# DLRM tower on one core: the once-per-tile folds and far-field products issued by GpSimd instead of VectorE

## The chip, the cores and the metric

The kernel runs on one core of a Trainium2 chip. The metric is device time in microseconds (us) of one execution, the median of several runs. The profile names the engines PE (TensorE), PEld (TensorE's weight loads), DVE (VectorE), ACT (ScalarE), POOL (GpSimd) and SP (SyncE, which here only issues DMAs).

## The reference, cut to what matters

1024 samples look up one row of 32 values in each of 32 tables. Two layers of field products follow, each ending in 128 maps; both are summed over the 32 columns d, and a small network of matrix products stands behind. All of it is float32.

```python
e = jnp.stack([tbl_0[ids[:, 0]], ..., tbl_31[ids[:, 31]]], axis=1)   # 1024 x 32 fields x 32
x0 = prev = e
for W in (filter_0, filter_1):
    z = jnp.einsum('bhd,bmd->bhmd', x0, prev)        # every field with every map
    cur = relu(jnp.einsum('bpd,pn->bnd', z.reshape(b, h * m, d), W[0]))
    prev = cur; outs.append(cur)
h = jnp.concatenate([jnp.sum(jnp.concatenate(outs, axis=1), axis=-1), dense_ctx], axis=1)
y = relu(relu(h @ W_top1 + b_top1) @ W_top2 + b_top2) @ W_top3
```

## The kernel before, in words

**Tiles, blocks, steps.** 1024 samples are 8 tiles of 128. A block is one tile at 4 of the 32 columns, 512 values on each of 128 partitions, so a tile has 8 blocks and there are 64. Each engine runs a list of steps i; a step has 16 places q, and at each place the engine does what the tables `PE_AT`, `ACT_AT`, `DVE_AT` and `POOL_AT` (L48 to L52) put there. Steps -4 to 15 and 48 to 65 are written out one by one; steps 16 to 47 are a loop of 16 steps run twice (`run_steps`, L163; TensorE's loop has 4 steps), so that DVE, ACT and POOL jump back once, between step 31 and step 32. The work is a pipeline over blocks: in step i layer 2 multiplies blocks i and i-1, layer 1 prepares blocks i+1 to i+4, and sums of block i-2 are taken.

**Layer 1.** POOL gathers the rows of a tile with 32 indirect DMAs, four in each of eight steps (places 2, 6, 10, 13, L236). In the step where (i+4) is a multiple of 8, once per tile, the products of fields 16 apart are made: DVE multiplies 128x512 (`fifth_product`, place 1, L442), ACT rounds the product (place 7, L365), DVE subtracts to get the low part (`fifth_low`, place 10, L450). Each step DVE transposes a block (`turn_rows`, place 13, L460), SP writes it to memory and reads it back as `rot` and `base`; DVE multiplies pairs (L433), ACT rounds them (L328), POOL takes their low part, 128x1024 at a time (`pair_low`, places 7 and 10, L248), and PE sums the products. ACT takes the result to `cur` and `cur_h`, POOL makes the low part `cur_l` (place 3, L295).

**Layer 2.** In each place PE makes two groups of 3 matmuls: one that ACT scales by a field's value (L349) and one that DVE multiplies and adds into `chain` (L483). POOL folds ACT's half with a DMA (L254) and an addition (L262, places 0, 4, 8, 12) into `scaled_sum`, from which DVE's chain starts. PE may reuse a bank when DVE's chain or ACT's scaling of one to three groups before is done (`groups_done`, L620). DVE halves the four chains of a block in two operations (`halve_chains`, L495, places 8 and 2: `chain` twice as input, `halves` out), joins them (L503, place 5) and adds the rectified block to `run2` (L514 for a tile's first block, L517 otherwise, place 14).

**Sums over a tile.** Layer 1's `run1`: POOL adds each block's `cur` (L306, place 14). After a tile's eighth block DVE folds `run1` 4 to 2 to 1 (L543 128x256, L545 128x128) and clears it (L535, place 15, steps with (i+1) mod 8 = 7); POOL waits for the clearing (`cleared1`) before the next tile. Layer 2's `run2` is folded by the same two lines in place 14 of the steps with (i-2) mod 8 = 7.

Each engine works through its list in order; every `wait_ge` stops all that stands behind it on that engine. Two lines that say what a sentence can't:

```python
return n - (3 if place in (0, 2) else 1 if place in (1, QUARTERS - 1) else 2)      # groups_done
wait_count(pe, chained, GROUP * groups_done(n, GROUPS * d + g))                   # chained_group
```

Of the kernel before, what the change touches and what calls it, by code (L numbers as in the profile page):

```python
# [29 lines left out]
P = 128  # L30
# [19 lines left out]
DVE_AT = {"halve": (8, 2), "join": 5, "sum": 14, "multiply_2": (3, 4, 6, 7), "fifth_4": 1,  # L50
          "fifth_low_4": 10, "turn_4": 13, "fold": 15}
POOL_AT = {"sum": 0, "cur_low_1": 3, "pair_low_2": (7, 10), "cur_sum_1": 14, "gather": (2, 6, 10, 13)}  # L52
# [10 lines left out]
def build_program(nc, ids, tables, w1a, w1b, w2, identity, dense, wt1, wt1d, b1, wt2, b2, wt3, turned, out):  # L63
    with ExitStack() as ctx:
# [3 lines left out]
        def sem(name):  # L68
            return ctx.enter_context(nc.semaphore(name))
# [83 lines left out]
        halved1, halved2, cleared1 = sem("halved1"), sem("halved2"), sem("cleared1")  # L153
# [5 lines left out]
        def has(i, inner, ahead):  # L159

            return inner or 0 <= i + ahead < BLOCKS

# [64 lines left out]
        def _(pool):  # L227
# [23 lines left out]

            def fold_scaled(k, d):

                pool.dma_start(scaled[:, d, 0:2, :], scaled[:, d, 2:4, :], accum_op=ALU.add  # L254
                               ).then_inc(folded_in[d % 2], 16)
# [9 lines left out]
            def step(i, r, inner):  # L265
# [11 lines left out]
                for q in range(QUARTERS):  # L277
# [20 lines left out]
                    if q == POOL_AT["cur_sum_1"] and has(i, inner, 1):  # L298

                        if (r + 1) % PER_TILE == 0:  # L300
                            tiles = (i - r) // PER_TILE + (r + 1) // PER_TILE if inner else (i + 1) // PER_TILE
                            pool.wait_ge(cleared1, tiles + 1)
                        wait_count(pool, cur_summed, i + 1)
                        pool.wait_ge(cur_ready, i + 2)
                        run = run1[:].rearrange("p d b -> p (d b)")
                        pool.tensor_tensor(run, run, cur[:, 1 - r % 2], ALU.add).then_inc(cur_summed, 1)  # L306
# [102 lines left out]
        def _(dve):  # L409
            dve.memset(last_hl[64:P].bitcast(F32), 0.0).then_inc(last_padded, 1)  # L410
            dve.memset(run1[:], 0.0).then_inc(cleared1, 1)
# [23 lines left out]
            def fifth_product(i, r, inner):  # L435

                if has(i, inner, 4) and (r + 4) % PER_TILE == 0:
                    tile4 = (r + 4) // PER_TILE
                    dve.wait_ge(gathered[tile4 % 2], (i - r) * F + 16 * F * (tile4 // 2 + 1) if inner
                                else 16 * F * (tile4 // 2 + 1))  # L440
                    wait_count(dve, fifth_lo, tiles_before(i, r, inner, 4))
                    dve.tensor_tensor(fifth[:], rows[:, tile4 % 2, 0:HALF_F, :], rows[:, tile4 % 2, HALF_F:F, :],  # L442
                                      ALU.mult).then_inc(fifth_made, 1)

            def fifth_low(i, r, inner):

                if has(i, inner, 4) and (r + 4) % PER_TILE == 0:
                    tile4 = (r + 4) // PER_TILE
                    dve.wait_ge(fifth_hi, tiles_before(i, r, inner, 4) + 1)
                    dve.tensor_tensor(rows[:, tile4 % 2, F + HALF_F:2 * F, :].bitcast(F32R), fifth[:],  # L450
                                      rows[:, tile4 % 2, F:F + HALF_F, :], ALU.subtract).then_inc(fifth_lo, 1)
# [53 lines left out]
            def sum_layer2(i, r, inner):  # L505
# [13 lines left out]
                if (r - 2) % PER_TILE == PER_TILE - 1:  # L519
                    dve.wait_ge(out2_summed, i - 1)  # L520
                    t = tiles_before(i, r, inner, -2)
                    features = feat2_rows[:, t, :] if isinstance(t, int) \
                        else feat2_rows[:, bass.ds(t, 1), :].rearrange("p a n -> p (a n)")
                    fold(t, features, run2, halved2, folded2)

            def fold_layer1(i, r, inner):

                if has(i, inner, 1) and (r + 1) % PER_TILE == PER_TILE - 1:
                    dve.wait_ge(cur_summed, i + 2)
                    t = tiles_before(i, r, inner, 1)  # L530
                    cols = bass.ds((i - r) * (P // PER_TILE) + P * ((r + 1) // PER_TILE), P) if inner \
                        else slice(P * t, P * t + P)
                    fold(t, feat1[:, cols], run1, halved1, folded1)
                    dve.wait_ge(folded1, t + 1)
                    dve.memset(run1[:], 0.0).then_inc(cleared1, 1)  # L535

            def tiles_before(i, r, inner, ahead):

                return (i - r) // PER_TILE + (r + ahead) // PER_TILE if inner else (i + ahead) // PER_TILE

            def fold(t, features, run, halved, folded):

                dve.tensor_tensor(run[:, 0:2, :], run[:, 0:2, :], run[:, 2:4, :], ALU.add).then_inc(halved, 1)  # L543
                dve.wait_ge(halved, t + 1)
                dve.tensor_tensor(features, run[:, 0, :], run[:, 1, :], ALU.add).then_inc(folded, 1)  # L545

            def step(i, r, inner):
                for q in range(QUARTERS):
# [4 lines left out]
                    if q == DVE_AT["fifth_4"]:  # L553
                        fifth_product(i, r, inner)
                    if q == DVE_AT["fifth_low_4"]:
                        fifth_low(i, r, inner)
# [205 lines left out]
```

## Time and profile before

| | |
|---|---|
| median of 3 runs | 1744.23 us (1743.28 to 1744.66) |
| the profiled execution, its own time | 1748.27 us |
| its span on the core | 1745.3 us |
| TensorE's mean granted clock | 0.996 |
| busy share PE / DVE / ACT / POOL | 95% / 88% / 78% / 76% |

The span runs from the first to the last instruction of the program. A group row gives an instruction's line, engine, shape and count, then busy us and mean ns, then the idle time of the engine just before them with what ended it. A timeline row gives the start in us from the span's beginning, the length in us, the instruction, and in brackets the idle time before it with its releaser; "issue" there is time in which the engine waited for nothing that the profile shows. Matmuls overlap, and the end of one is modelled: the time between starts says more than the busy share.

### The profile page before, as it was taken

To read this page: it belongs to the slowest core of one execution; us is meant where nothing else is said; L and a number is where in the kernel's file an instruction comes from. 1 tells how busy PE (TensorE), PEld (TensorE's weight loads), DVE (VectorE), ACT (ScalarE), POOL (GpSimd) and SP (SyncE) were. 2 spreads that over 40 slices of the span, in tenths; PEclk is the share of its full clock that TensorE was granted. 3 is DMA by queue.
4 is the path that set the end of the run, shared out by engine and by line. 5 is a ranking of instruction groups with operands and counts; after the bars stand their busy time and mean duration, and the time that the engine had idled before them with its cause. 6 is when DMAs were issued, how large, how long until landed. Compare 5 with 4: busy or idle time off the path is not lost.

```text
span 1745.3 us, 32809 instructions
## 1 busy us (share of the span) xinstructions
PE 1651.5 (95%) x7080; PEld 1321.4 (76%) x7080; DVE 1531.1 (88%) x4742; ACT 1365.3 (78%) x4502; POOL 1333.7 (76%) x1036
## 2 busy tenths in 40 slices
PE   0299999999999999999999999999999999999998
PEld 0268788887887788788877888888888878888863
DVE  1249999999999999999989999999999999899884
ACT  1298888888888888888868888888888888888850
POOL 7688888888887888888878888878888876666530
PEclk9999999999999999999999999999999999999999
DMA  3467666776676667767756766776677666766430
GB/s 105 138 146 162 156 139 156 159 161 133 155 161 156 132 155 163 159 133 158 163 119 157 162 136 154 160 160 133 157 162 160 134 154 154 162 130 156 85 73 0
DMA packets 131701, 248.76 MB, mean 143 GB/s; under 512 B 24129, under 2 KB 53057, under 8 KB 131426
## 3 DMA queue, kind: packets, MB, share of 16 engines
q0 software_dynamic: 45056, 138.44, 43.5%
q1 hardware_dynamic: 86498, 109.02, 19.9%
q14 instruction: 136, 1.11, 0.2%
q8 instruction: 11, 0.18, 0.0%
HBM read 100.57 MB, written 12.59 MB: 65 GB/s over the span
## 4 chain that ended last, share of the span: by engine, by line
PE 91%; DVE 2%; POOL 2%; issue 1%; ACT 1%; DMA 1%; SPq 0%; DVEq 0%; ACTq 0%
PE bank L591 30%; PE bank L592 29%; PE bank L593 29%; POOL rows L236 2%; DVE chain L483 1%; ACT work L349 1%; PE bank L667 1%; PE bank L611 1%; DVE run L517 1%; DVE run L543 0%; PE bank L659 0%; PE bank L657 0%; PE bank L658 0%; DMA base<-turned 0%; POOL pair_lo L248 0%
## 5 line engine op out<-in xcount | busy, mean ns | idle before, releaser
L349 ACT ACTIVATE work<-bank,x_rows 128x128 f32<-128x128 f32 x4096 | 1150.0, 389 | 250.4 <-PE bank L593 243.3
L483 DVE SCALAR_TENSOR_TENSOR chain<-bank,x_rows,chain 128x128 f32<-128x128 f32 x3072 | 850.1, 342 | 56.1 <-PE bank L593 47.4
L591 PE MATMUL bank<-w_h,cur_h 128*128 128x512 f32 x2048 | 807.9, 394 | 13.4 <-DVE chain L483 10.1
L592 PE MATMUL bank<-w_h,cur_l 128*128 128x512 f32 x2048 | 798.8, 390 | 0.0
L593 PE MATMUL bank<-w_l,cur_h 128*128 128x512 f32 x2048 | 798.5, 390 | 0.0
L591 PEld LDWEIGHTS bank<-w_h,cur_h 128*128 128x128 f32 x2048 | 384.9, 188 | 126.3 <-DVE chain L483 38.8
L593 PEld LDWEIGHTS bank<-w_l,cur_h 128*128 128x128 f32 x2048 | 385.0, 188 | 81.2
L592 PEld LDWEIGHTS bank<-w_h,cur_l 128*128 128x128 f32 x2048 | 385.3, 188 | 76.0
L262 POOL TENSOR_TENSOR scaled_sum<-work 128x512 f32<-128x512 f32 x256 | 341.1, 1332 | 72.8 <-ACT work L349 64.5
L248 POOL TENSOR_TENSOR pair_lo<-pair_z,pair_hi 128x1024 fp32r<-128x1024 f32 x128 | 328.9, 2570 | 63.6 <-ACT pair_hi L328 36.9
L483 DVE SCALAR_TENSOR_TENSOR chain<-bank,x_rows,scaled_sum 128x128 f32<-128x128 f32 x1024 | 286.1, 342 | 62.6 <-PE bank L593 58.0
L236 POOL DMA_INDIRECT rows<-tbl,ids_now x256 | 272.5, 1064 | 70.1 <-issue 65.2
L254 POOL DMA_DIRECT2D work<-work x256 | 236.9, 926 | 0.0
L295 POOL TENSOR_TENSOR cur_l<-cur,cur_h 128x512 fp32r<-128x512 f32 x64 | 105.8, 1652 | 149.1 <-ACT cur_h L381 78.9
L433 DVE TENSOR_TENSOR pair_z<-rot,bank 128x512 f32<-128x512 f32 x256 | 172.8, 677 | 22.2 <-ACT bank L361 14.5
L591 PE MATMUL bank<-pair_hi,w_h 128*128 128x512 f32 x256 | 101.7, 397 | 75.6 <-POOL pair_lo L248 75.6
L328 ACT ACTIVATE pair_hi<-pair_z 128x1024 fp32r<-128x1024 f32 x128 | 137.5, 1075 | 6.2 <-DVE pair_z L433 4.8
L591 PEld LDWEIGHTS bank<-pair_hi,w_h 128*128 128x128 f32 x256 | 48.9, 191 | 86.8 <-issue 76.0
L592 PE MATMUL bank<-pair_hi,w_l 128*128 128x512 f32 x256 | 101.1, 395 | 0.0
L593 PE MATMUL bank<-pair_lo,w_h 128*128 128x512 f32 x256 | 100.9, 394 | 0.0
L495 DVE TENSOR_TENSOR halves<-chain 128x512 f32<-128x512 f32 x128 | 94.2, 736 | 0.0
L306 POOL TENSOR_TENSOR run<-run,cur 128x512 f32<-128x512 f32 x64 | 89.1, 1393 | 0.0
(54 smaller groups left out, 590.0 us busy)
## 6 DMA issues: line engine op xcount, KB each, us to landing
work<-work POOLq DMA_DIRECT2D x256, 512.0 KB, 4.9
rot<-turned SPq DMA_DIRECT2D x256, 256.0 KB, 4.7
base<-turned SPq DMA_DIRECT2D x64, 256.0 KB, 4.6
turned<-columns SPq DMA_DIRECT2D x256, 32.0 KB
last_hl<-turned SPq DMA_DIRECT2D x128, 64.0 KB, 4.3
rows<-tbl,ids_now POOLq DMA_INDIRECT x256, 4.3
turned<-columns SPq DMA_DIRECT2D x256, 16.0 KB
work<-w SPq DMA_DIRECT2D x1, 2048.0 KB, 9.3
```

The costliest lines, as they stand in the source:

```text
L236: pool.indirect_dma_start(rows[:, parity, f, :], None, tables[f], bass.IndirectOffsetOnAxis(ids_now[:, parity, f:f + 1], 0)).then_inc(gath ...
L248: pool.tensor_tensor(pair_lo[:, 2 * g:2 * g + 2, :], pair_z[:, 2 * g:2 * g + 2, :], pair_hi[:, 2 * g:2 * g + 2, :].bitcast(F32), ALU.subtr ...
L254: pool.dma_start(scaled[:, d, 0:2, :], scaled[:, d, 2:4, :], accum_op=ALU.add).then_inc(folded_in[d % 2], 16)
L262: pool.tensor_tensor(scaled_sum[:, d, :], scaled[:, d, 0, :], scaled[:, d, 1, :], ALU.add).then_inc(scaled_summed, 1)
L295: pool.tensor_tensor(cur_l[:, (r + 1) % 4].rearrange("p d b -> p (d b)"), cur[:, 1 - r % 2], cur_h[:, (r + 1) % 4].rearrange("p d b -> p ( ...
L328: act.activation(pair_hi[:, 2 * g:2 * g + 2, :], pair_z[:, 2 * g:2 * g + 2, :], ACT.Copy).then_inc(pair_hi_ready, 1)
L349: mul = act.activation(scaled[:, d, g, N * j:N * j + N], bank[:, U_SCALED[q], N * j:N * j + N], ACT.Copy, scale=x_rows[:, r % 8, f, d:d + 1])
L433: dve.tensor_tensor(pair_z[:, a, :], rot[:, (r + ahead) % 2, a, :], bank[:, BASE, :], ALU.mult).then_inc(paired, 1)
L483: dve.scalar_tensor_tensor(chain[:, d, j, :], bank[:, U_CHAINED[GROUPS * d + g], N * j:N * j + N], x_rows[:, slot % 8, GROUP * (GROUPS + g ...
L591: pe.matmul(acc, wh, hi, start=start, stop=False)
L592: pe.matmul(acc, wl, hi, start=False, stop=False)
L593: return pe.matmul(acc, wh, lo, start=False, stop=stop)
```

## The change

It moves work between the lists of DVE and POOL and shifts one place; what is computed stays the same.

- Both folds are POOL's: `run1` in place 15 of the same step as before, behind POOL's own last addition; `run2` in place 1 of the step after. The fold of the last tile's `run2` stays with DVE.
- The far fields' product goes to POOL, place 1 of the same step, and its low part to POOL, place 11. For the first tile both stay with DVE, ahead of the loop. DVE's transposition of a tile's first block goes from place 13 to place 15.
- `run1` is not cleared. POOL adds nothing in place 14 for a tile's first block and adds the first two blocks' `cur` to each other for its second (`cur_summed` then rises by 2); that addition waits for the fold of the tile before. The semaphore `cleared1` goes.
- The halving of a block's last two chains goes from place 2 to place 1.

```diff
--- before.py
+++ after.py
@@ -47,9 +47,9 @@
 
 PE_AT = {"pairs_2": (12, 13, 14, 15, 15)}
 ACT_AT = {"cur_1": 1, "cur_high_1": 2, "pair_high_2": (6, 9), "fifth_high_4": 7, "rows_4": 12, "base_3": 14}
-DVE_AT = {"halve": (8, 2), "join": 5, "sum": 14, "multiply_2": (3, 4, 6, 7), "fifth_4": 1,
-          "fifth_low_4": 10, "turn_4": 13, "fold": 15}
-POOL_AT = {"sum": 0, "cur_low_1": 3, "pair_low_2": (7, 10), "cur_sum_1": 14, "gather": (2, 6, 10, 13)}
+DVE_AT = {"halve": (8, 1), "join": 5, "sum": 14, "multiply_2": (3, 4, 6, 7), "turn_4": 13, "first_turn_4": 15}
+POOL_AT = {"sum": 0, "cur_low_1": 3, "pair_low_2": (7, 10), "cur_sum_1": 14, "gather": (2, 6, 10, 13),
+           "fold2": 1, "fifth_4": 1, "fifth_low_4": 11, "fold1_1": 15}
 TURNED = 3 * F
 HALF_F = F // 2
 
@@ -150,7 +150,7 @@
         out2_made, out2_summed = sem("out2_made"), sem("out2_summed")
         rows_turned, feat2_ready = sem("rows_turned"), sem("feat2_ready")
         folded1, folded2 = sem("folded1"), sem("folded2")
-        halved1, halved2, cleared1 = sem("halved1"), sem("halved2"), sem("cleared1")
+        halved1, halved2 = sem("halved1"), sem("halved2")
         top_in, bias_in = sem("top_in"), sem("bias_in")
         top_made, top_act, top_dve, y_out = sem("top_made"), sem("top_act"), sem("top_dve"), sem("y_out")
 
@@ -159,6 +159,10 @@
         def has(i, inner, ahead):
 
             return inner or 0 <= i + ahead < BLOCKS
+
+        def tiles_before(i, r, inner, ahead):
+
+            return (i - r) // PER_TILE + (r + ahead) // PER_TILE if inner else (i + ahead) // PER_TILE
 
         def run_steps(engine, step, unroll, first, last):
 
@@ -248,6 +252,48 @@
                     pool.tensor_tensor(pair_lo[:, 2 * g:2 * g + 2, :], pair_z[:, 2 * g:2 * g + 2, :],
                                        pair_hi[:, 2 * g:2 * g + 2, :].bitcast(F32), ALU.subtract
                                        ).then_inc(pair_lo_ready[g], 1)
+
+            def fifth_product(i, r, inner):
+
+                if has(i, inner, 4) and (r + 4) % PER_TILE == 0 and (inner or i > -4):
+                    tile4 = (r + 4) // PER_TILE
+                    pool.wait_ge(gathered[tile4 % 2], (i - r) * F + 16 * F * (tile4 // 2 + 1) if inner
+                                else 16 * F * (tile4 // 2 + 1))
+                    wait_count(pool, fifth_lo, tiles_before(i, r, inner, 4))
+                    pool.tensor_tensor(fifth[:], rows[:, tile4 % 2, 0:HALF_F, :], rows[:, tile4 % 2, HALF_F:F, :],
+                                      ALU.mult).then_inc(fifth_made, 1)
+
+            def fifth_low(i, r, inner):
+
+                if has(i, inner, 4) and (r + 4) % PER_TILE == 0 and (inner or i > -4):
+                    tile4 = (r + 4) // PER_TILE
+                    pool.wait_ge(fifth_hi, tiles_before(i, r, inner, 4) + 1)
+                    pool.tensor_tensor(rows[:, tile4 % 2, F + HALF_F:2 * F, :].bitcast(F32R), fifth[:],
+                                      rows[:, tile4 % 2, F:F + HALF_F, :], ALU.subtract).then_inc(fifth_lo, 1)
+
+            def fold(t, features, run, halved, folded):
+
+                pool.tensor_tensor(run[:, 0:2, :], run[:, 0:2, :], run[:, 2:4, :], ALU.add).then_inc(halved, 1)
+                pool.wait_ge(halved, t + 1)
+                pool.tensor_tensor(features, run[:, 0, :], run[:, 1, :], ALU.add).then_inc(folded, 1)
+
+            def fold_layer1(i, r, inner):
+
+                if has(i, inner, 1) and (r + 1) % PER_TILE == PER_TILE - 1:
+                    pool.wait_ge(cur_summed, i + 2)
+                    t = tiles_before(i, r, inner, 1)
+                    cols = bass.ds((i - r) * (P // PER_TILE) + P * ((r + 1) // PER_TILE), P) if inner \
+                        else slice(P * t, P * t + P)
+                    fold(t, feat1[:, cols], run1, halved1, folded1)
+
+            def fold_layer2(i, r, inner):
+
+                if has(i, inner, -3) and (r - 3) % PER_TILE == PER_TILE - 1:
+                    pool.wait_ge(out2_summed, i - 2)
+                    t = tiles_before(i, r, inner, -3)
+                    features = feat2_rows[:, t, :] if isinstance(t, int) \
+                        else feat2_rows[:, bass.ds(t, 1), :].rearrange("p a n -> p (a n)")
+                    fold(t, features, run2, halved2, folded2)
 
             def fold_scaled(k, d):
 
@@ -297,13 +343,23 @@
                                            ).then_inc(cur_lo_ready, 1)
                     if q == POOL_AT["cur_sum_1"] and has(i, inner, 1):
 
-                        if (r + 1) % PER_TILE == 0:
-                            tiles = (i - r) // PER_TILE + (r + 1) // PER_TILE if inner else (i + 1) // PER_TILE
-                            pool.wait_ge(cleared1, tiles + 1)
-                        wait_count(pool, cur_summed, i + 1)
-                        pool.wait_ge(cur_ready, i + 2)
-                        run = run1[:].rearrange("p d b -> p (d b)")
-                        pool.tensor_tensor(run, run, cur[:, 1 - r % 2], ALU.add).then_inc(cur_summed, 1)
+                        run, place = run1[:].rearrange("p d b -> p (d b)"), (r + 1) % PER_TILE
+                        if place == 1:
+                            wait_count(pool, folded1, tiles_before(i, r, inner, 1))
+                            pool.wait_ge(cur_ready, i + 2)
+                            pool.tensor_tensor(run, cur[:, r % 2], cur[:, 1 - r % 2], ALU.add).then_inc(cur_summed, 2)
+                        elif place:
+                            pool.wait_ge(cur_summed, i + 1)
+                            pool.wait_ge(cur_ready, i + 2)
+                            pool.tensor_tensor(run, run, cur[:, 1 - r % 2], ALU.add).then_inc(cur_summed, 1)
+                    if q == POOL_AT["fold1_1"]:
+                        fold_layer1(i, r, inner)
+                    if q == POOL_AT["fold2"]:
+                        fold_layer2(i, r, inner)
+                    if q == POOL_AT["fifth_4"]:
+                        fifth_product(i, r, inner)
+                    if q == POOL_AT["fifth_low_4"]:
+                        fifth_low(i, r, inner)
                     for n in range(4):
                         if POOL_AT["gather"][n] == q and fetch:
                             gather(4 * group + n, parity)
@@ -408,7 +464,6 @@
         @block.vector
         def _(dve):
             dve.memset(last_hl[64:P].bitcast(F32), 0.0).then_inc(last_padded, 1)
-            dve.memset(run1[:], 0.0).then_inc(cleared1, 1)
             dve.wait_ge(w1_in, 32)
             dve.tensor_tensor(w1a_raw, w1a_raw, w1b_raw, ALU.add).then_inc(w1_summed, 1)
             dve.wait_ge(w1_hi, 2)
@@ -432,23 +487,13 @@
                     wait_count(dve, pair_used, 3 * (i + ahead - 1) + a // 2 + 1)
                     dve.tensor_tensor(pair_z[:, a, :], rot[:, (r + ahead) % 2, a, :], bank[:, BASE, :], ALU.mult).then_inc(paired, 1)
 
-            def fifth_product(i, r, inner):
-
-                if has(i, inner, 4) and (r + 4) % PER_TILE == 0:
...
+            def first_fifth():
+
+                dve.wait_ge(gathered[0], 16 * F)
+                dve.tensor_tensor(fifth[:], rows[:, 0, 0:HALF_F, :], rows[:, 0, HALF_F:F, :], ALU.mult).then_inc(fifth_made, 1)
+                dve.wait_ge(fifth_hi, 1)
+                dve.tensor_tensor(rows[:, 0, F + HALF_F:2 * F, :].bitcast(F32R), fifth[:],
+                                  rows[:, 0, F:F + HALF_F, :], ALU.subtract).then_inc(fifth_lo, 1)
 
             def turn_rows(i, r, inner):
 
@@ -516,33 +561,12 @@
                     dve.wait_ge(out2_summed, i - 2)
                     dve.scalar_tensor_tensor(flat_run, source, 0.0, flat_run, ALU.max, ALU.add
                                              ).then_inc(out2_summed, 1)
-                if (r - 2) % PER_TILE == PER_TILE - 1:
-                    dve.wait_ge(out2_summed, i - 1)
-                    t = tiles_before(i, r, inner, -2)
-                    features = feat2_rows[:, t, :] if isinstance(t, int) \
-                        else feat2_rows[:, bass.ds(t, 1), :].rearrange("p a n -> p (a n)")
-                    fold(t, features, run2, halved2, folded2)
-
-            def fold_layer1(i, r, inner):
-
-                if has(i, inner, 1) and (r + 1) % PER_TILE == PER_TILE - 1:
-                    dve.wait_ge(cur_summed, i + 2)
...
+                if not inner and i == BLOCKS + 1:
+                    dve.wait_ge(out2_summed, BLOCKS)
+                    dve.tensor_tensor(run2[:, 0:2, :], run2[:, 0:2, :], run2[:, 2:4, :], ALU.add).then_inc(halved2, 1)
+                    dve.wait_ge(halved2, TILES)
+                    dve.tensor_tensor(feat2_rows[:, TILES - 1, :], run2[:, 0, :], run2[:, 1, :], ALU.add
+                                      ).then_inc(folded2, 1)
 
             def step(i, r, inner):
                 for q in range(QUARTERS):
@@ -550,11 +574,9 @@
                         chain_group(i, r, inner, q // GROUPS, q % GROUPS)
                     if q == DVE_AT["halve"][0]:
                         halve_chains(i, inner, 0)
-                    if q == DVE_AT["fifth_4"]:
-                        fifth_product(i, r, inner)
-                    if q == DVE_AT["fifth_low_4"]:
-                        fifth_low(i, r, inner)
-                    if q == DVE_AT["turn_4"]:
+                    if not inner and i == -4 and q == 1:
+                        first_fifth()
+                    if q == DVE_AT["first_turn_4" if (r + 4) % PER_TILE == 0 else "turn_4"]:
                         turn_rows(i, r, inner)
                     for a in range(4):
                         if q == DVE_AT["multiply_2"][a]:
@@ -565,8 +587,6 @@
                         join_chains(i, inner)
                     if q == DVE_AT["sum"]:
                         sum_layer2(i, r, inner)
-                    if q == DVE_AT["fold"]:
-                        fold_layer1(i, r, inner)
 
             run_steps(dve, step, 16, 16, 48)
```

## Rows read from the trace of the kernel before

**Rows 1.** The page: the span, and each engine's busy time, share and instructions.

```profile
span 1745.3 us, 32809 instructions
PE 1651.5 (95%) x7080; PEld 1321.4 (76%) x7080; DVE 1531.1 (88%) x4742; ACT 1365.3 (78%) x4502; POOL 1333.7 (76%) x1036
```

**Rows 2.** Timeline, PE: L611, each step's last matmul (steps 19, 20, 21; 27, 28; 31, 32, 33, 34).

```profile
581.10 0.39 PE L611 MATMUL bank<-last_hl,w_e 128*128 128x512 f32 x1
607.24 0.39 PE L611 MATMUL bank<-last_hl,w_e 128*128 128x512 f32 x1
632.10 0.39 PE L611 MATMUL bank<-last_hl,w_e 128*128 128x512 f32 x1
...
782.51 0.39 PE L611 MATMUL bank<-last_hl,w_e 128*128 128x512 f32 x1
807.61 0.39 PE L611 MATMUL bank<-last_hl,w_e 128*128 128x512 f32 x1
...
882.27 0.39 PE L611 MATMUL bank<-last_hl,w_e 128*128 128x512 f32 x1
913.26 0.39 PE L611 MATMUL bank<-last_hl,w_e 128*128 128x512 f32 x1
938.09 0.39 PE L611 MATMUL bank<-last_hl,w_e 128*128 128x512 f32 x1
964.07 0.39 PE L611 MATMUL bank<-last_hl,w_e 128*128 128x512 f32 x1
```

**Rows 3.** Timeline, DVE: step 20 with the far product, then steps 21, 24, 28 and 33.

```profile
585.39 0.68 DVE L442 TENSOR_TENSOR fifth<-rows 128x512 f32<-128x512 f32 x1
...
587.02 1.70 DVE L495 TENSOR_TENSOR halves<-chain 128x512 f32<-128x512 f32 x1
...
612.87 0.68 DVE L495 TENSOR_TENSOR halves<-chain 128x512 f32<-128x512 f32 x1
...
659.33 0.48 DVE L535 MEMSET run<- 128x512 f32 x1 [0.17 <-DVE feat L545]
...
788.44 0.68 DVE L495 TENSOR_TENSOR halves<-chain 128x512 f32<-128x512 f32 x1
...
938.36 1.45 DVE L543 TENSOR_TENSOR run<-run 128x256 f32<-128x256 f32 x1
```

**Rows 4.** Timeline, POOL: steps 19 to 21 and 34.

```profile
578.38 1.06 POOL L236 DMA_INDIRECT rows<-tbl,ids_now  x1 [0.31 <-DVE columns L460]
...
582.96 0.92 POOL L254 DMA_DIRECT2D work<-work  x1
...
586.89 1.29 POOL L295 TENSOR_TENSOR cur_l<-cur,cur_h 128x512 fp32r<-128x512 f32 x1 [1.63 <-ACT cur_h L381]
...
613.02 1.69 POOL L295 TENSOR_TENSOR cur_l<-cur,cur_h 128x512 fp32r<-128x512 f32 x1 [1.88 <-ACT cur_h L381]
...
938.25 1.29 POOL L262 TENSOR_TENSOR scaled_sum<-work 128x512 f32<-128x512 f32 x1 [0.48 <-ACT work L349]
```

**Rows 5.** By tile and line: duration min/median/max in ns, first and last start.

```profile
L517 DVE SCALAR_TENSOR_TENSOR run<-out,run x56: 676/1628/1902, 178.3 to 1714.1; 128x512 f32<-128x512 f32 x56
L543 DVE TENSOR_TENSOR run<-run x16: 424/680/1464, 256.7 to 1714.8; 128x256 f32<-128x256 f32 x16
```

**Rows 6.** Timeline, DVE: the first chain operations after the jump back.

```profile
885.92 0.61 DVE L483 SCALAR_TENSOR_TENSOR chain<-bank,x_rows,scaled_sum 128x128 f32<-128x128 f32 x2 [2.37 <-PE bank L593]
890.05 0.61 DVE L483 SCALAR_TENSOR_TENSOR chain<-bank,x_rows,scaled_sum 128x128 f32<-128x128 f32 x2 [3.52 <-issue]
```

**Rows 7.** The page: POOL's groups, and from issue to landing of the gathers.

```profile
L262 POOL TENSOR_TENSOR scaled_sum<-work 128x512 f32<-128x512 f32 x256 | 341.1, 1332 | 72.8 <-ACT work L349 64.5
L248 POOL TENSOR_TENSOR pair_lo<-pair_z,pair_hi 128x1024 fp32r<-128x1024 f32 x128 | 328.9, 2570 | 63.6 <-ACT pair_hi L328 36.9
...
rows<-tbl,ids_now POOLq DMA_INDIRECT x256, 4.3
```

**Rows 8.** Timeline, step 33: DVE's halving in place 8 and POOL's second pair_low.

```profile
928.69 0.69 DVE L495 TENSOR_TENSOR halves<-chain 128x512 f32<-128x512 f32 x1
...
928.94 2.72 POOL L248 TENSOR_TENSOR pair_lo<-pair_z,pair_hi 128x1024 fp32r<-128x1024 f32 x1
```

More of the change, by code:

```diff
@@ L433, in pair_mul @@
                     dve.tensor_tensor(pair_z[:, a, :], rot[:, (r + ahead) % 2, a, :], bank[:, BASE, :], ALU.mult).then_inc(paired, 1)
-            def fifth_product(i, r, inner):
-                if has(i, inner, 4) and (r + 4) % PER_TILE == 0:
[L438 to L451, printed above, removed]
+            def first_fifth():
[4 more added lines that the diff above has]
+                                  rows[:, 0, F:F + HALF_F, :], ALU.subtract).then_inc(fifth_lo, 1)
             def turn_rows(i, r, inner):
@@ L518, in sum_layer2 @@
                                              ).then_inc(out2_summed, 1)
-                if (r - 2) % PER_TILE == PER_TILE - 1:
-                    dve.wait_ge(out2_summed, i - 1)
-                    t = tiles_before(i, r, inner, -2)
-                    features = feat2_rows[:, t, :] if isinstance(t, int) \
-                        else feat2_rows[:, bass.ds(t, 1), :].rearrange("p a n -> p (a n)")
-                    fold(t, features, run2, halved2, folded2)
-            def fold_layer1(i, r, inner):
-                if has(i, inner, 1) and (r + 1) % PER_TILE == PER_TILE - 1:
-                    dve.wait_ge(cur_summed, i + 2)
[L530 to L545, printed above, removed]
+                if not inner and i == BLOCKS + 1:
[4 more added lines that the diff above has]
+                                      ).then_inc(folded2, 1)
             def step(i, r, inner):
```

## The prediction

> **What bounds the kernel now.** I read the page first, then each step's length from the timeline of TensorE, then DVE and POOL in the steps that stand out, and last the jump of the loop. The page has PE busy for 95% of the span, DVE for 88% and POOL for 76% [rows 1]. The reader is to see that PE sets the pace and that DVE has little room; the shares say nothing yet of which steps lose time.
>
> The ends of the steps do. An ordinary step inside the loop lasts 632.10 - 607.24 = 24.86 us [rows 2]. Three kinds are longer:
> - steps with the far product on DVE: 607.24 - 581.10 = 26.14, or 1.28 over the ordinary one. There are five like this (steps 4, 12, 20, 36 and 52); two others (28 and 44) last 807.61 - 782.51 = 25.10, only 0.24 over;
> - steps behind a fold of `run2`: 964.07 - 938.09 = 25.98, or 1.12 over; six of them, and the seventh loses nothing;
> - the step behind the jump: 913.26 - 882.27 = 30.99, or 6.13 over, once.
>
> Together 5 x 1.28 + 2 x 0.24 + 6 x 1.12 = 13.6 us lie in the once-per-tile steps and 6.1 us at the jump. All other steps stand on PE's floor.
>
> DVE shows why. In step 20 the far product takes 0.68 us, and the halving two places on takes 1.70 us where in step 28 and in the ordinary step 21 it takes 0.68 [rows 3]. The 1.70 began at 587.02, just after POOL's `cur_l` had begun at 586.89 [rows 4]. Step 28 has the same two extra DVE operations without that meeting and loses 0.24. So about 1.0 of the 1.28 is the halving standing behind POOL, and the work itself nearly fits. The fold shows the same: L543 takes 0.424 us at its shortest [rows 5] and 1.45 in step 33 [rows 3], where POOL's L262 began 0.11 us before it [rows 4]. That a DVE operation with two inputs in SBUF waits out a POOL operation already running is thus in the rows. The Trainium skill says it as a rule (SBUF — State Buffer, Who interferes with whom): such an operation and a GpSimd operation that reads SBUF exclude each other, and the second to start blocks for the whole of the first. The trace agrees, 1.70 against 0.68. By that rule alone every addition to POOL's list is a risk for DVE; it is the fourth case below.
>
> **The change, part by part.** *Taken from DVE:* both folds, product and low part from the second tile on, and eight clearings of 0.48 [rows 3] (plus one at the start, beside the loads). No such work is left in DVE's loop, so the 13.6 us go if POOL does the work in time and without new meetings. The first tile's product and the last fold stay on DVE, and I cost them at nothing: the one waits for the first gathers as before, the other stands beside the second layer of the small network.
>
> *Added to POOL:* product and low part are 128x512 with two inputs, as L262, 1.33 us each [rows 7]. The 128x256 and 128x128 additions have no row on POOL. Bounds: not under the line through L248 (1024 elements, 2.57) and L262 (512, 1.33) [rows 7], so 0.71 and 0.40; not over 1.33 each. I take 0.71 and 0.40, since both rows lie on that line. Per tile that is 2 x 1.33 + 2 x 1.11 = 4.9 us; one L306 less (about 1.3, like L262) leaves 3.6 us in eight steps. POOL has 24% idle [rows 1], some 48 us in eight steps of 24.9. What counts is the place:
> - *product, place 1.* POOL ends the fold's DMA issue at 582.96 + 0.92 = 583.88 [rows 4]. The tile's last gather, issued at 578.38 [rows 4], lands after some 4.3 [rows 7], at 582.7, so no wait stops POOL's list. Product to 585.2, gather to 586.6 (1.08 and 0.3 of issue): `cur_l` may start at 586.89, where it waited 1.63 for ACT. It costs nothing, and the cover is that wait. If the gather landed 1.5 later, `cur_l` and the additions behind it would be that late, and ACT, which scales into the freed halves, next.
> - *low part, place 11.* It pushes the next L262, gather and L306 back by 1.33. DVE needs the result only at place 15, some 5 us on; DVE's chain takes that L262 from the next step on. POOL catches up in the 1.88 that `cur_l` waits in step 21 [rows 4].
> - *run2's fold, place 1*: 1.1 us in front of `cur_l`'s wait again. *run1's fold, place 15*: 1.1 us, caught up the same way.
>
> *DVE's transposition, place 13 to 15, once per tile:* SP's eight writes and seven reads of that block start some 3 us later. The first use of that block is ACT's at place 14 of the next step, some 22 us on, so nothing is late.
>
> *No clearing, first addition dropped:* the wait for `cleared1` goes; instead `cur` of a tile's first block stays unsummed for a step longer. ACT's next write to that half waits for POOL's place 14 and stands three places behind it. Nothing.
>
> *Halving at place 1 instead of 2:* no work more or less. In the ordinary step it began at 612.87 [rows 3], POOL's `cur_l` at 613.02 [rows 4], 0.15 apart; `cur_l` then took 1.69 instead of the 1.29 of step 20. At place 1 it begins some 1.3 earlier. In the step with the product it begins about 585.39, where L442 stood [rows 3], and POOL's product ends at 585.2: bounds 0 and one L262 of 1.33, I take 0 to 0.2, which the step's slack covers, as step 28 shows.
>
> *The jump.* DVE stops 2.37, does two chain operations, and stops again for 3.52 with no releaser in the trace [rows 6]; the loss is 6.13. Nothing removes the jump. But ahead of DVE's loop the list gets shorter by 15 or so instructions (a clearing at the start, two more clearings, three folds of two, two products, two low parts and their waits), so the second stop can fall elsewhere. If what DVE waits for still comes at 890.05, and DVE meets it only some 15 instructions later, it has done two whole chain groups and a halving by 888.8 (1.04 + 1.04 + 0.68) and stops about 1.2 instead of 3.5: 2.3 us back. Ends: nothing back, or all 6.1; I take 2.3, the case worked out from these two rows. The Trainium skill (Runtime: NRT & Kernel Launch, Instruction fetch mechanics) says that a taken branch whose target is outside the window held waits for a fetch, and that prefetch is sequential. By that rule the first stop stays, and the second depends on where in a block the loop begins; no run here shows the blocks.
>
> **Sum.** 13.6, less 0.05 left in each of 13 steps, is 13.0; with 2.3 it is 15.3 us. The profiled execution took 1748.27 (span 1745.3 [rows 1] and 3.0 around it), so 1733.0 for it. The median of the runs shown, 1744.23, lies 4.0 below; off it the same sum gives 1729.0.
>
> **Rivals.**
> 1. *Only the folds come back* (chance 0.13): product and halving meet in place 1, or the low part delays POOL, and the far steps keep their loss; the jump stays. 6.7 back, 1737.5. For it: 585.2 against 585.39. Against: a halving held for 0.3 is less than the slack seen in step 28.
> 2. *The jump gives back nothing or all*: part of the forecast, 1731.2 or 1725.
> 3. *No measurable change* (0.08): the loss is DVE's jam with POOL in another place, for instance `run1`'s fold behind L517, which is held by L306 already (median 1628 against 676 at its shortest [rows 5]); the stalls move instead of going. 1741 to 1747. Against: places 14 and 15 are where DVE waits for PE, and only POOL's lateness would carry over.
> 4. *Slower* (0.06): the meeting of a DVE operation with a POOL one moves into ordinary steps. The halving in place 8 begins 0.25 us before POOL's second `pair_low` [rows 8]. Were POOL that much earlier, the halving would stand behind 2.57 [rows 7]; less the 1.4 or so that a step absorbs (two extra operations in step 28 cost 0.24), that is 1.2 us in each of some 60 steps, 72 us, about 1816; in the tile steps alone it would be near no change. It decides from 0.25 us on. For it: `cur_l` gets 0.4 shorter. Against: `pair_low` waits for ACT's rounding, not for POOL, and the earlier halving puts DVE ahead, not behind.
>
> That the change doesn't do what it says is not a case of its own: the list shows the moves.
>
> **How the numbers follow.** The forecast (13.0 back, the jump anywhere between) has 0.73 and lies from 1725 to 1732. The range adds rival 1 at its upper end and the whole jump at its lower: 1724 to 1738. About 0.2%, 3.5 us, is what a measurement of this kernel tells from no change. Faster by more: 0.73 + 0.13 = 0.86; within: 0.08; slower: 0.06.
>
> **What would show it.** L611 every 24.9 us in steps 20, 28, 34 and 36, and no halving of 1.7. L306 56 times instead of 64. POOL's L295 near 1.3. The step behind the jump under 30.99, with DVE's second stop behind the halving. The forecast is wrong if the far steps stay near 26.1 or if halvings in place 8 grow past 0.7.

## The result, and the profile after

The changed kernel takes 1724.35 us (1723.43 to 1725.22, 4 runs) against 1744.14 before: ratio 0.9883, 95% interval 0.9871 to 0.9896. That is 19.8 us less where the sum gave 15.3, and it lies at the low end of the range; set against the median the forecast started from, 0.9883 x 1744.23 = 1723.8 falls just below it.

The page of the profiled execution (1724.73 us), to be read beside [rows 1]:

```profile
span 1722.9 us, 32782 instructions
PE 1636.7 (95%) x7080; PEld 1326.6 (77%) x7080; DVE 1486.5 (86%) x4689; ACT 1360.8 (79%) x4502; POOL 1331.3 (77%) x1072
```

DVE is busy for 45 us less, and POOL for 2 us less in all although it has more to do, as `cur_l` takes 82.9 us where it took 105.8. What became of the time is in the ends of the steps. The timeline of PE, each step's last matmul (L631 is the old L611), steps 19 to 21, then 31 to 34:

```profile
575.82 0.39 PE L631 MATMUL bank<-last_hl,w_e 128*128 128x512 f32 x1
600.53 0.39 PE L631 MATMUL bank<-last_hl,w_e 128*128 128x512 f32 x1
625.40 0.39 PE L631 MATMUL bank<-last_hl,w_e 128*128 128x512 f32 x1
...
872.46 0.39 PE L631 MATMUL bank<-last_hl,w_e 128*128 128x512 f32 x1
899.83 0.39 PE L631 MATMUL bank<-last_hl,w_e 128*128 128x512 f32 x1
924.54 0.39 PE L631 MATMUL bank<-last_hl,w_e 128*128 128x512 f32 x1
949.24 0.39 PE L631 MATMUL bank<-last_hl,w_e 128*128 128x512 f32 x1
```

Step 20 with the far product lasts 24.71 (26.14 in [rows 2]), step 34 behind a fold 24.70 (25.98), the step behind the jump 27.37 (30.99). The reader is to see a fourth thing: an ordinary step in the loop, 33, lasts 24.71 too, not 24.86. From step 1 on all steps but the jump's now stand there, save 21 and 37, which still last 24.87.

The waits say who held the small part back. One row of the wait view of the kernel before; columns are total us, times, longest:

```profile
PEld bank L591 <- DVE chain L483: 38.8, 95, 3.7
```

After the change:

```profile
PEld bank L611 <- DVE chain L528: 8.0, 13, 1.5
```

Ninety-five waits for DVE's chain are many more than the once-per-tile steps and the jump account for. One of them in an ordinary step of the loop, step 22 of the kernel before, in the timeline of the weight loads:

```profile
649.31 0.19 PEld L591 LDWEIGHTS bank<-w_h,cur_h 128*128 128x128 f32 x1 [0.25 <-DVE chain L483]
```

PE's next weights wait 0.25 us for DVE's chain.

POOL's moved work, in the timeline of step 20 (L263 is the product, L341 `cur_l`):

```profile
577.81 0.92 POOL L300 DMA_DIRECT2D work<-work  x1
578.44 1.62 POOL L263 TENSOR_TENSOR fifth<-rows 128x512 f32<-128x512 f32 x1
580.23 1.51 POOL L240 DMA_INDIRECT rows<-tbl,ids_now  x1 [0.17 <-issue]
581.70 1.36 POOL L341 TENSOR_TENSOR cur_l<-cur,cur_h 128x512 fp32r<-128x512 f32 x1
```

DVE's halving in the same step, in DVE's timeline:

```profile
580.11 0.68 DVE L540 TENSOR_TENSOR halves<-chain 128x512 f32<-128x512 f32 x1
```

The product ends at 580.06 and the halving begins at 580.11: they miss each other by 0.05 us, and no wait for the gathers shows. DVE after the jump, against [rows 6]:

```profile
875.86 1.13 DVE L528 SCALAR_TENSOR_TENSOR chain<-bank,x_rows,scaled_sum 128x128 f32<-128x128 f32 x4 [2.65 <-PE bank L613]
...
877.94 0.68 DVE L540 TENSOR_TENSOR halves<-chain 128x512 f32<-128x512 f32 x1
880.21 2.16 DVE L528 SCALAR_TENSOR_TENSOR chain<-bank,x_rows,chain 128x128 f32<-128x128 f32 x8 [1.60 <-issue]
```

The second stop stands behind two chain groups and a halving, and lasts 1.60 instead of 3.52.

### The profile page after: what moved, and what is told of

The parts are those of the page before. It is cut to its first block, busy times and chain, and to the rows that moved or that the text cites. A ratio compares the mean times of both kernels' runs of the same rounds, so it can differ in the third digit from the quotient of the medians.

```text
span 1722.9 us, 32782 instructions
## 1 busy us (share of the span) xinstructions
PE 1636.7 (95%) x7080; PEld 1326.6 (77%) x7080; DVE 1486.5 (86%) x4689; ACT 1360.8 (79%) x4502; POOL 1331.3 (77%) x1072
## 4 chain that ended last, share of the span: by engine, by line
PE 93%; POOL 2%; ACT 1%; issue 1%; DVE 1%; DMA 1%; SPq 0%; DVEq 0%; ACTq 0%
PE bank L611 30%; PE bank L612 30%; PE bank L613 30%; POOL rows L240 2%; ACT work L405 1%; PE bank L631 1%; PE bank L687 1%; DVE chain L528 0%; PE bank L679 0%; PE bank L677 0%; PE bank L678 0%; POOL pair_lo L252 0%; DMA base<-turned 0%; PE bank L695 0%; ACT pair_hi L384 0%
## 5 line engine op out<-in xcount | busy, mean ns | idle before, releaser
L611 PE MATMUL bank<-w_h,cur_h 128*128 128x512 f32 x2048 | 800.0, 391 | 6.1 <-DVE chain L528 2.8
L611 PEld LDWEIGHTS bank<-w_h,cur_h 128*128 128x128 f32 x2048 | 384.3, 188 | 98.2 <-ACT work L405 8.3
L252 POOL TENSOR_TENSOR pair_lo<-pair_z,pair_hi 128x1024 fp32r<-128x1024 f32 x128 | 325.0, 2540 | 79.7 <-DVE chain L528 41.4
L611 PE MATMUL bank<-pair_hi,w_h 128*128 128x512 f32 x256 | 101.8, 398 | 75.2 <-POOL pair_lo L252 75.2
L341 POOL TENSOR_TENSOR cur_l<-cur,cur_h 128x512 fp32r<-128x512 f32 x64 | 82.9, 1296 | 107.9 <-DVE chain L528 62.2
L611 PEld LDWEIGHTS bank<-pair_hi,w_h 128*128 128x128 f32 x256 | 49.1, 192 | 86.2 <-issue 75.9
L540 DVE TENSOR_TENSOR halves<-chain 128x512 f32<-128x512 f32 x128 | 87.5, 684 | 0.0
L562 DVE SCALAR_TENSOR_TENSOR run<-out,run 128x512 f32<-128x512 f32 x56 | 71.8, 1282 | 0.0
```

The costliest lines, as they stand in the source:

```text
L252: pool.tensor_tensor(pair_lo[:, 2 * g:2 * g + 2, :], pair_z[:, 2 * g:2 * g + 2, :], pair_hi[:, 2 * g:2 * g + 2, :].bitcast(F32), ALU.subtr ...
L540: dve.tensor_tensor(halves[:, first:first + 2], chain[:, first:first + 2, 0:2, :], chain[:, first:first + 2, 2:4, :], ALU.add).then_inc(ch ...
L611: pe.matmul(acc, wh, hi, start=start, stop=False)
```

## The experiments

**The kernel before again.** No edit.

> The kernel before, unchanged. The profiled execution of before took 1748.27 us against a median of 1744.1, and its steps differ from the changed kernel's by 22.4 us where the medians differ by 19.8. Theory: the jump's loss varies from run to run and the profiled one was a dear one; then the ordinary steps in the loop are 24.87 again, the far steps 26.1 again, and only the step behind the jump differs from 30.99. Rival: the dear part is spread over all steps; then the ordinary steps are shorter than 24.87.

1744.26 us (one run). The ends of the steps around the jump:

```profile
881.02 0.39 PE L611 MATMUL bank<-last_hl,w_e 128*128 128x512 f32 x1
910.63 0.39 PE L611 MATMUL bank<-last_hl,w_e 128*128 128x512 f32 x1
```

The jump's step lasts 29.61 here against 30.99; far steps 26.0 to 26.2 (25.1 in steps 28 and 44), fold steps 25.8 to 26.0 again. Ordinary steps in the loop are 24.79 to 24.87, so a little of the dear execution was spread as well (0.6 us over 19 steps). This is the trace to set the changed kernel against. Summed over the steps from 1 on, above 24.71 each, before has 7.7 us in the far steps, 7.2 behind folds of `run2`, 1.1 behind folds of `run1`, 2.1 in ordinary steps of the loop, 0.4 in those outside, 4.9 at the jump; after has 2.7 at the jump and 0.0 to 0.3 in each other group. That is 20.7 us, of which what lies ahead of step 1 took back 1.5: it ends at 104.9 us here and at 106.4 in the changed kernel's trace.

**The halving alone.** On the kernel before:

```diff
-DVE_AT = {"halve": (8, 2), ...
+DVE_AT = {"halve": (8, 1), ...
```

> The kernel before with the halving in place 1 instead of 2 and nothing else. Theory: place 2 cost twice: each step in the loop lost 0.15 us to a chain that came late at PE's place 12, and in five far steps the halving stood behind cur_l. Then ordinary steps in the loop are 24.71, far steps about 25.0, fold steps still near 26, the jump near 31: 32 x 0.15 + 5 x 1.05 = 10 us less than before, about 1734. Rival: the moved work made the room and the place is idle detail; then 1744, with 24.87 and 26.1 as before.

1737.09 us, ratio 0.9954 (0.9940 to 0.9967), against 1745.83 for the kernel before on that chip: 8.7 less. (The runs were made on several chips; each ratio is to the kernel before on the same one.) Ends of steps 19 to 21:

```profile
578.13 0.39 PE L611 MATMUL bank<-last_hl,w_e 128*128 128x512 f32 x1
603.25 0.39 PE L611 MATMUL bank<-last_hl,w_e 128*128 128x512 f32 x1
627.95 0.39 PE L611 MATMUL bank<-last_hl,w_e 128*128 128x512 f32 x1
```

The far step lasts 25.12, the ordinary one 24.70; step 34, behind a fold, still 25.94. One place of one operation, with no work less on any engine, gives back the ordinary steps' loss (2.1 to nothing) and 5.0 of the far steps' 7.7. The rival falls.

**The halving back.** The changed kernel with `"halve": (8, 2)`.

> The changed kernel with the halving back in place 2. Theory: ordinary steps in the loop go from 24.71 back to 24.87, about 32 x 0.15 = 4.8 us more, 1729; in the far steps the halving begins before cur_l again and costs nothing more. Rival (the moved work made the room): 24.71 stays and the time stays at 1724.

1731.63 us, ratio 0.9918 (0.9905 to 0.9932), some 6 to 7 more than the changed kernel. Ends of steps 15 and 16, then 19 to 21, in PE's timeline:

```profile
476.12 0.39 PE L631 MATMUL bank<-last_hl,w_e 128*128 128x512 f32 x1
502.24 0.39 PE L631 MATMUL bank<-last_hl,w_e 128*128 128x512 f32 x1
...
576.76 0.39 PE L631 MATMUL bank<-last_hl,w_e 128*128 128x512 f32 x1
601.62 0.39 PE L631 MATMUL bank<-last_hl,w_e 128*128 128x512 f32 x1
626.48 0.39 PE L631 MATMUL bank<-last_hl,w_e 128*128 128x512 f32 x1
```

DVE's timeline in step 16:

```profile
481.96 1.78 DVE L540 TENSOR_TENSOR halves<-chain 128x512 f32<-128x512 f32 x1
```

POOL's in the same step:

```profile
481.91 1.28 POOL L341 TENSOR_TENSOR cur_l<-cur,cur_h 128x512 fp32r<-128x512 f32 x1 [2.02 <-ACT cur_h L437]
```

Ordinary steps in the loop are 24.79 to 24.87 again, and more than was expected happens: in step 16 the halving comes 0.05 us behind `cur_l`, takes 1.78, and the step lasts 26.12. The same race as in step 20 of before, lost in a step that has no far product. The far step 20 lasts 24.86, no longer than the ordinary one behind it. So with the halving left in place 2 the moved work alone frees the far and fold steps: together they are 1.0 us above 24.71, where the kernel before taken again has 14.9.

**The fold of `run2` on DVE, in place 14 and in place 1.** Both are the changed kernel with the same two additions on DVE instead of POOL; only the place differs.

```diff
 # place 14 of the step of the last sum, as before
+                if (r - 2) % PER_TILE == PER_TILE - 1 and (inner or i < BLOCKS + 1):
+                    dve.wait_ge(out2_summed, i - 1)
...
+                    dve.tensor_tensor(run2[:, 0:2, :], run2[:, 0:2, :], run2[:, 2:4, :], ALU.add).then_inc(halved2, 1)
 # place 1 of the step after
+                    if q == 1:
+                        fold_layer2_dve(i, r, inner)
```

> The changed kernel with the fold of run2 back on DVE in place 14, behind the sum, as before the change. Theory: the first addition starts just after POOL's place-0 addition and waits it out, 1.4 instead of 0.42 us, and the steps behind a fold last 25.8 to 26.0 again while all others stay at 24.71: 6 x 1.2 = 7 us more, 1731. Rival: with the halving in place 1 DVE has the room for this fold too; then 24.9 and 1725.

> The changed kernel with the same fold on DVE, but in place 1 of the step after, where POOL issues a gather and has no operation on tiles. DVE does the same work as in the run with the fold in place 14. Theory (the meeting with POOL is what costs): the first addition takes 0.42, the steps with the fold last 24.7 to 24.9, time 1724.4 to 1725.5. Rival (DVE's added work is what costs): 25.8 as with the fold in place 14, 1731.

In place 14: 1731.15 us, ratio 0.9912 (0.9895 to 0.9928). In place 1: 1727.15, ratio 0.9888 (0.9871 to 0.9904). Ends of steps 33 and 34, place 14:

```profile
927.14 0.39 PE L637 MATMUL bank<-last_hl,w_e 128*128 128x512 f32 x1
953.07 0.39 PE L637 MATMUL bank<-last_hl,w_e 128*128 128x512 f32 x1
```

DVE's first addition there:

```profile
927.54 1.40 DVE L567 TENSOR_TENSOR run<-run 128x256 f32<-128x256 f32 x1
```

The ends of the same steps, place 1:

```profile
925.54 0.39 PE L642 MATMUL bank<-last_hl,w_e 128*128 128x512 f32 x1
950.84 0.39 PE L642 MATMUL bank<-last_hl,w_e 128*128 128x512 f32 x1
```

And its first addition:

```profile
929.83 0.41 DVE L576 TENSOR_TENSOR run<-run 128x256 f32<-128x256 f32 x1
```

The addition takes 0.41 away from POOL and 1.40 behind it, as expected, but the step without the meeting still lasts 25.30, not 24.9. Of the 1.22 us that step 34 loses with the fold in place 14, 0.63 go with the meeting; 0.59 stay, and no halving is held in that step, so I read them as DVE's work in that place. Both theories hold half; mine was too strong.

**Product and low part back on DVE.** The changed kernel with `fifth_product` (place 1), `fifth_low` (place 10) and the first transposition (place 13) as before; the halving stays in place 1.

> The changed kernel with the far fields' product (place 1), its low part (place 10) and the tile's first transposition (place 13) back on DVE; halving stays in place 1. Theory: the halving now follows the product at about 586.0 of the old trace's step 20 and begins before cur_l, so no meeting; the far steps last 25.05 to 25.15 as with the halving alone moved: 7 x 0.38 = 2.7 more, 1727. Rival (the work itself cost the 1.28): 26.0, 1733.

1727.28 us, ratio 0.9886 (0.9870 to 0.9903). Ends of steps 19 and 20:

```profile
575.57 0.39 PE L639 MATMUL bank<-last_hl,w_e 128*128 128x512 f32 x1
600.69 0.39 PE L639 MATMUL bank<-last_hl,w_e 128*128 128x512 f32 x1
```

Far steps are 25.03 to 25.15, as with the halving alone moved. So with the halving in place 1 taking this work from DVE is worth 2.6 us over seven steps, and the rest of the far steps' 7.7 was the meeting. The jump's step is 28.47, between before and after; DVE's list ahead of the loop is 9 instructions shorter here than before, in the changed kernel 15 (two products, two low parts and two waits are back). DVE's second stop stands between the two as well, behind seven chain operations:

```profile
880.74 0.35 DVE L534 SCALAR_TENSOR_TENSOR chain<-bank,x_rows,chain 128x128 f32<-128x128 f32 x1 [2.58 <-issue]
```

**The place of DVE's loop in its list.** Clearings of single columns of an unused tile, ahead of the loop, beside the loads. First 21 of them, the tile in the middle of the others:

```diff
         feat1 = sb("feat1", [P, B])
+        pad = sb("pad", [P, 32])
...
+            for n in range(21):
+                dve.memset(pad[:, n:n + 1], 0.0)
             run_steps(dve, step, 16, 16, 48)
```

> The changed kernel with 21 one-column clearings of an unused tile ahead of DVE's loop, which stand beside the loads of the start. In the changed kernel DVE's second stop after the jump came before its 22nd instruction or so, in the kernel before before its 7th, and its list ahead of the loop is 15 shorter. Theory: the stop belongs to a fixed place in DVE's list every 128 instructions; with 21 more the loop begins on such a place, the second stop is not there within the next 100 instructions, and the step behind the jump goes from 27.4 to under 25.2: 1722. Rival: the stop comes a fixed time after the jump, wherever the list stands: no change, 1724.4.

1760.51 us, ratio 1.0087 (1.0073 to 1.0101): 36 us slower than the changed kernel, which neither theory had. Every step from step 1 on lasts 25.33, and the jump's 25.63. The jump loses 0.3, as the theory had it; the rest is another thing, so the next run puts the tile behind `wt2_sb`, where it moves nothing.

> The changed kernel with 21 one-column clearings of an unused tile ahead of DVE's loop, the unused tile now behind all others, so that no other tile moves. In the run before it stood in the middle and moved the weights by 128 bytes. Theory: the matmuls keep their 226.7 ns from start to start, the 25.33 us steps of that run came from the moved tiles, and the step behind the jump loses under 0.5 instead of 2.66: 1722. Rival: the clearings or the new place of the loop slow every step: 25.33 again, 1760.

1722.37 us, ratio 0.9859 (0.9843 to 0.9876). Ends of steps 31 and 32:

```profile
872.63 0.39 PE L634 MATMUL bank<-last_hl,w_e 128*128 128x512 f32 x1
898.51 0.39 PE L634 MATMUL bank<-last_hl,w_e 128*128 128x512 f32 x1
```

DVE's timeline behind the jump:

```profile
876.21 1.13 DVE L529 SCALAR_TENSOR_TENSOR chain<-bank,x_rows,scaled_sum 128x128 f32<-128x128 f32 x4 [2.84 <-PE bank L616]
...
878.29 0.68 DVE L541 TENSOR_TENSOR halves<-chain 128x512 f32<-128x512 f32 x1
878.89 2.15 DVE L529 SCALAR_TENSOR_TENSOR chain<-bank,x_rows,chain 128x128 f32<-128x128 f32 x8
```

The first stop stays, the second is gone, and the step lasts 25.88 instead of 27.37. It loses 1.17, not under 0.5; why more than the 0.3 of the run with the slow matmuls was not tried. With 15 instead of 21 clearings:

> The changed kernel with 15 clearings ahead of DVE's loop, the unused tile behind all others: DVE's loop begins as far down its list as in the kernel before. Theory (the second stop belongs to a place in the list): it comes again after two chain operations, and the step behind the jump lasts 29.6 to 31 instead of 27.4; time 1727. Rival (it comes a fixed time after the jump): 27.4, 1724.

1727.26 us (one run). Ends of steps 31 and 32:

```profile
871.15 0.39 PE L634 MATMUL bank<-last_hl,w_e 128*128 128x512 f32 x1
902.27 0.39 PE L634 MATMUL bank<-last_hl,w_e 128*128 128x512 f32 x1
```

DVE behind the jump:

```profile
874.80 0.61 DVE L529 SCALAR_TENSOR_TENSOR chain<-bank,x_rows,scaled_sum 128x128 f32<-128x128 f32 x2 [2.90 <-PE bank L616]
878.88 0.61 DVE L529 SCALAR_TENSOR_TENSOR chain<-bank,x_rows,scaled_sum 128x128 f32<-128x128 f32 x2 [3.47 <-issue]
```

With the list as long as before, the stop is back behind two chain operations, 3.47 long, and the step lasts 31.12. Where the stop begins belongs to a place in DVE's list. When it ends is nearly a fixed time: DVE goes on 7.78 us after the end of step 31 before ([rows 2] and [rows 6]), 7.75 in the changed kernel and 7.73 here. So the later DVE comes to that place, the shorter it stops.

**The moved tiles.** The unused tile in the middle and no instruction added, 128 and then 256 bytes a partition:

```diff
+        pad = sb("pad", [P, 32])      # the second time [P, 64]
```

> The changed kernel with an unused tile of 128 bytes a partition in the middle of its tiles and no instruction added, so that w1, w2 and what stands behind them lie 128 bytes further on. Theory: the matmuls go from 226.7 to 232.4 ns from start to start and every step to 25.33, 1760 as in the run with the clearings; the jump loses 2.66 as in the changed kernel. Rival: 24.71, 1724, and the slow matmuls had another cause.

> The same with 256 bytes. If what counts is how far the weights of layer 2 lie from a multiple of 256 bytes, as the two placings so far would have it, this is the changed kernel again: 24.71, 1724. If any move away from the placing of the kernel is slow, 25.33, 1760.

128 bytes: 1762.9 us, the jump's step 2.1 above the others. 256 bytes: 1724.39. One run each. Ends of steps 19 and 20 with 128 bytes:

```profile
587.59 0.39 PE L632 MATMUL bank<-last_hl,w_e 128*128 128x512 f32 x1
612.91 0.39 PE L632 MATMUL bank<-last_hl,w_e 128*128 128x512 f32 x1
```

With 256 bytes:

```profile
575.44 0.39 PE L632 MATMUL bank<-last_hl,w_e 128*128 128x512 f32 x1
600.15 0.39 PE L632 MATMUL bank<-last_hl,w_e 128*128 128x512 f32 x1
```

25.32 against 24.71 for the same 109 matmuls: on average 232.3 against 226.7 ns from start to start.

## Why the prediction fell short

**The step that failed** is "All other steps stand on PE's floor". I took 24.86 us, the ordinary step of the loop, for what PE needs. It needs 24.71, which steps outside the loop showed already, end of steps 48 and 49 of the kernel before:

```profile
1290.09 0.39 PE L611 MATMUL bank<-last_hl,w_e 128*128 128x512 f32 x1
1314.80 0.39 PE L611 MATMUL bank<-last_hl,w_e 128*128 128x512 f32 x1
```

The same 109 matmuls, 24.71. The 0.15 was DVE's chain coming late once a step, and both the halving's move alone (24.70) and its return (24.86) show it. The terms that this left out, from the trace of before taken again: 2.1 + 0.4 us in ordinary steps, 0.15 in each of the 13 far and fold steps (2.0), and 1.1 in the steps behind `run1`'s fold, which I had not costed at all. That is 5.6 us, and 15.3 + 5.6 = 20.9 against the 20.7 that the steps gave back; the 1.5 ahead of step 1 go the other way.

**Moving the halving: "no work more or less", costed at nothing.** Wrong by the most, though not by all of the 8.7 us that it is worth alone: 5.0 of them lie in the far steps, which the sum already had back from the moved work, and either part frees them from the meeting. What the sum lacks is what the halving's return costs the changed kernel, 6 to 7 us. I saw the 0.15 us between it and `cur_l` and took it only as a margin; it is a race. Before lost it in five far steps, where the halving came 0.11 to 0.14 us behind; where it came 0.01 to 0.03 behind, as in steps 10 and 26, it still took 0.68, and `cur_l` took 1.84 to 1.87. Why an ordinary step gains is read, not tried on its own. DVE's timeline of step 21, just ahead of the halving at 612.87 in [rows 3]:

```profile
611.83 1.13 DVE L483 SCALAR_TENSOR_TENSOR chain<-bank,x_rows,chain 128x128 f32<-128x128 f32 x4 [0.23 <-PE bank L593]
```

Behind that wait DVE has none for PE until 629.67, so in place 2 the halving's 0.68 us push back all that follows; in place 1 it stands ahead of that wait and uses its 0.23 us.

**The far steps.** "About 1.0 of the 1.28 is the halving standing behind POOL": right: the halving's move took 5.0 us from five steps, and the work back on DVE costs 0.32 to 0.44 a step. The 13.0 for far and fold steps was near too: with the halving back in place 2 the moved work gives 13.8.

**The folds.** The meeting was named rightly, but half of the loss, 0.59 of 1.22, stayed when the same fold stood on DVE away from POOL.

**POOL's side.** As put: no gather waited for, `cur_l`'s wait took up the product, and no new stall but the 0.16 us of steps 21 and 37, which follow the low part; whether that is the cause was not tried. Two sizes were off: the product takes 1.62 instead of 1.33, as it begins while POOL's DMA issue still runs (it ends 1.33 behind that issue, where the sum had it), and the 128x256 addition 1.07 at the median:

```profile
L276 POOL TENSOR_TENSOR run<-run x15: 736/1068/1082, 254.5 to 1637.3; 128x256 f32<-128x256 f32 x15
```

At its shortest it takes 0.736 where the line through two rows gave 0.71. The 0.2 us that I had left between product and halving is 0.05; in step 36 the halving begins as the product ends. That they miss each other is luck.

**The jump.** "Stops about 1.2 instead of 3.5: 2.3 us back": it stops 1.60, and 4.9 - 2.7 = 2.2 us came back against before taken again. That this is so near to 2.3 is luck in part: against the execution that it was worked out from, the jump's step gave back 3.6. That the second stop begins at a place in the list and ends at a time is shown by the runs with clearings; that DVE waits there for instructions is argued. The Trainium skill (Runtime: NRT & Kernel Launch, Instruction fetch mechanics) states that a taken branch to a target outside the window held forces a fetch before execution goes on, and that prefetch is sequential. The second stop, 3.47 and with no releaser, agrees with it, and so does its moving along the list; the first, 2.90 in that run, the profile puts down to a matmul of PE.

**Rivals.** None came. The meeting in place 8, the slower case, did not: the halving's longest is 1.18 us after, 1.72 before.

**What stays open:** whether the 1.5 us more ahead of step 1 in the changed kernel are the change or the spread between runs (step 0 ends at 104.9 and 105.6 in the two traces of before, at 105.0 to 106.7 in the changed kernel and its variants); and the clearing's part in the 1.1 of `run1`'s steps, which was not tried apart.

## What to carry to other kernels

Take the floor of the bounding engine from the shortest equal stretch anywhere in the trace, not from the commonest one: a small loss in every step looks like the floor. Where a VectorE operation with two inputs in SBUF and a GpSimd operation start within a few tenths of a us of each other, try moving one of them a place before moving work between engines. After a jump back in a long list, count where the loop begins; the changed kernel with 21 idle clearings ahead of the loop (1722.37, ratio 0.9859) was faster than both kernels, by 1.5 us in the jump's step against the changed one, though its interval still touches that of the changed kernel.

## What had not been expected of the hardware

Moving tiles by 128 bytes a partition, with no instruction changed, made the 109 matmuls of a step 2.5% slower on average, 226.7 to 232.3 ns, at nearly the same granted clock (0.997 and 0.998); 256 bytes did nothing. Both layers' matmuls are slower; single ones of layer 2 take 229 to 238 ns from start to start where they took 227. So a distance of 128 bytes matters and twice that does not; which of the moved tiles (both layers' weights and the small network's) it is was not tried.
